# Weight-tile transposes moved behind the output product, the first FP4 block moved into the MX drain, and scale loads issued ahead of a store wait

### What does this kernel compute?

```python
def _mx_dequant(t):   # per block of 32 along the last dimension
    scales = jnp.maximum(max_abs / 448.0, 1e-30)
    q = (blocks / scales[..., None]).astype(jnp.float8_e4m3fn).astype(jnp.float32)
    return (q * scales[..., None]).reshape(rows, feat)
...
# L0 attention: scores are features x features
scaled = jnp.einsum('bsd,bse->bde', q, k) * scale
out = jnp.einsum('bde,bse->bsd', softmax(scaled, axis=1), v)
# L0 FFN (MX): mx_linear(x, w) = mx_dequant(x) @ mx_dequant(w).T, inner width 2048
out = mx_linear(silu(mx_linear(x, gate_w)) * mx_linear(x, up_w), down_w)
# L1 attention: decayed scan over the context, mean over time, layernorm(x + summary)
# L1 FFN (FP4): weights are table values times float16 scales per 128, inner width 1408
gate, up = split(x @ dequant_fp4(gate_up).T)
y = (silu(gate) * up) @ dequant_fp4(down).T
return y / sqrt(mean(y * y) + 1e-6)
...
x = x + tanh(g_xattn[0]) * L0_xattn(layernorm(x), ctx, ctx)
x = x + tanh(g_ffn[0]) * L0_ffn(layernorm(x), ...)
x = x + tanh(g_xattn[1]) * L1_xattn(layernorm(x), ctx, ...)
x = x + tanh(g_ffn[1]) * L1_ffn(layernorm(x), ...)
```

### Which lines change?

In the first attention, `turn_w` of a tick's second tile moves from between the two halves of the output product to behind the second half, and the high and low copies of that tile move from the end of that tick to the next tick, ahead of `w_absolute` on ScalarE and between `w_values` and `w_round` on VectorE. In the MX drain, the gate, up, scaling, silu and product of FP4's block 0 (group 0) go into the steps after the last unit, together with the decoding of block 8's values on VectorE; two residual additions move to the head of their steps. The scales of block 8 and the words of block 9 are issued when the last unit is reached, and the wait for the last x store comes after the scales of block 9.

```diff
 # first attention: scalar, vector, tensor
+            if at_tick(t - 2, 1) is not None:
+                w_high(at_tick(t - 2, 1))
             for k in (0, 1):
                 if at_tick(t, k) is not None:
                     w_absolute(at_tick(t, k), k)
...
-            if at_tick(t - 1, 1) is not None:
-                w_high(at_tick(t - 1, 1))
             if scored:
                 v_hi(n)
...
                     w_values(at_tick(t, k), k, t)
+            if at_tick(t - 2, 1) is not None:
+                w_low(at_tick(t - 2, 1))
             for k in (0, 1):
                 if at_tick(t, k) is not None:
                     w_round(at_tick(t, k), k)
...
-            if at_tick(t - 1, 1) is not None:
-                w_low(at_tick(t - 1, 1))
...
                 out(o, range(0, DB // 2))
-            if at_tick(t - 1, 1) is not None:
-                turn_w(at_tick(t - 1, 1))
...
                 out(o, range(DB // 2, DB))
+            if at_tick(t - 1, 1) is not None:
+                turn_w(at_tick(t - 1, 1))
 # MX steps: sync, tensor, scalar, vector
-            all_stored(sp)
             fp4_rest()
...
+                if u > NU + 1:
+                    fp4_early(u)
                 if 0 <= u - 3 < NU:
                     turn_h(u - 3)
+                if u == NU + 1:
+                    fp4_early(u)
                 if 0 <= u - 4 < NU:
                     down(u - 4)
...
-                fp4_early(u)
+                if u <= NU:
+                    fp4_early(u)
...
                     silu(u - 1)
+                if u > NU:
+                    fp4_early(u)
                 if 0 <= u - 3 < NU:
                     h_high(u - 3)
...
                     hidden(u - 1)
+                if NU < u <= NU + 2:
+                    add_y(visit_ending[u - 5])
+                if u > NU:
+                    fp4_early(u)
                 if 0 <= u - 3 < NU:
                     h_low(u - 3)
...
-                if u - 5 in visit_ending:
+                if u - 5 in visit_ending and not NU < u <= NU + 2:
                     add_y(visit_ending[u - 5])
 # FP4: sync (drain is NU, AHEAD is 8)
+            if u == drain:
+                for i in range(AHEAD * BCH, (AHEAD + 1) * BCH):
+                    load_scales(i)
+                load_words(AHEAD + 1)
         def rest():
-            load(1, 1)
-            load_summary(1)
-            for b in range(AHEAD, FB):
+            for b in range(AHEAD + 1, FB):
                 for i in range(b * BCH, (b + 1) * BCH):
                     load_scales(i)
-                    if i == b * BCH and b + 1 < FB:
-                        load_words(b + 1)
+                if b + 1 < FB:
+                    load_words(b + 1)
+                if b == AHEAD + 1:
+                    all_stored(sp)
+                    load(1, 1)
+                    load_summary(1)
 # FP4: vector; rest() leaves out what is done here for group 0, block 0
+            if u == drain + 1:
+                gate_group(0, 0, 0, 1)
+            if u == drain + 2:
+                gate_group(0, 0, 0, 2)
+                gate_group(0, 0, 0, 3)
+            if u == drain + 3:
+                for i in range(AHEAD * BCH, (AHEAD + 1) * BCH):
+                    weights(i)
+                product(0, 0, 0)
 # FP4: scalar; w_hi of block 8 now follows first_scaled of block 1 in rest()
+            if u == drain + 1:
+                first_scaled(0, 0, 0)
+            if u == drain + 2:
+                silu(0, 0, 0)
 # FP4: tensor
+            if u == drain + 1:
+                gate(0, 0, 0, (0, 1))
+            if u == drain + 2:
+                gate(0, 0, 0, (2, 3))
+            if u == drain + 3:
+                up(0, 0, 0)
```

More of the change, by code:

```diff
@@ L838, in sums_free @@
             eng.wait_ge(y_added, NV)
-        fp4 = fp4_ffn(nc, io, shared, m, place, overlay, c0_free, c2_free, all_down, first_group_stored, all_stored, banks_free, sums_free, out)
+        fp4 = fp4_ffn(nc, io, shared, m, place, overlay, c0_free, c2_free, all_down, first_group_stored, all_stored, banks_free, sums_free, NU, out)
         block = ctx.enter_context(nc.Block())
@@ L1288, in _, with fp4_ffn @@
             fp4_rest()
-def fp4_ffn(nc, io, shared, m, place, overlay, c0_free, c2_free, all_down, first_group_stored, all_stored, banks_free, sums_free, out):
+def fp4_ffn(nc, io, shared, m, place, overlay, c0_free, c2_free, all_down, first_group_stored, all_stored, banks_free, sums_free, drain, out):
     B = shared["summary"].shape[0]
@@ L1425, in first_group, with unless_drained, stage @@
         return stage
+    def unless_drained(body, b):
+        def stage(n, slot):
+            if b or not (isinstance(n, int) and n == 0):
+                body(n, slot, b)
+        return stage
     def sync(sp):
@@ L1650, in rest @@
             for b in range(FB):
-                stages.append(last_block(product, b))
-                stages.append((1, lambda n, slot, b=b: gate_group(n, slot, b, 1)))
-                stages.append((1, lambda n, slot, b=b: gate_group(n, slot, b, 2)))
+                lag, of_last = last_block(product, b)
+                stages.append((lag, of_last if b != 1 else unless_drained(product, 0)))
+                stages.append((1, unless_drained(lambda n, slot, b: gate_group(n, slot, b, 1), b)))
+                stages.append((1, unless_drained(lambda n, slot, b: gate_group(n, slot, b, 2), b)))
                 stages.append(last_block(h_part, b))
-                stages.append((1, lambda n, slot, b=b: gate_group(n, slot, b, 3)))
+                stages.append((1, unless_drained(lambda n, slot, b: gate_group(n, slot, b, 3), b)))
                 if b == 1:
                     stages.append((2, add_y))
-                stages.append((1, first_group(weights, b + AHEAD)))
+                if b:
+                    stages.append((1, first_group(weights, b + AHEAD)))
                 if b in between:
@@ L1793, in rest @@
             for b in range(FB):
-                stages.append((1, lambda n, slot, b=b: first_scaled(n, slot, b)))
+                stages.append((1, unless_drained(first_scaled, b)))
+                if b == 1:
+                    stages.append((1, first_group(w_hi, AHEAD)))
                 stages.append(last_block(h_part, b))
-                stages.append((1, lambda n, slot, b=b: silu(n, slot, b)))
+                stages.append((1, unless_drained(silu, b)))
                 if b == 0:
                     stages.append((2, squares_of))
-                stages.append((1, first_group(w_hi, b + AHEAD)))
+                if b:
+                    stages.append((1, first_group(w_hi, b + AHEAD)))
             run_pipeline(act.Fori, NG, U, 2, stages + [(0, x_part)], begin=1)
@@ L1882, in rest @@
             for b in range(FB):
-                stages.append((1, lambda n, slot, b=b: gate(n, slot, b, (0, 1, 2))))
+                stages.append((1, unless_drained(lambda n, slot, b: gate(n, slot, b, (0, 1, 2)), b)))
                 if b == 0:
@@ L1887, in rest @@
                     stages.append((1, lambda n, slot, b=b: down(n, slot, b - 2, halves[0])))
-                stages.append((1, lambda n, slot, b=b: gate(n, slot, b, (3,))))
+                stages.append((1, unless_drained(lambda n, slot, b: gate(n, slot, b, (3,)), b)))
                 if b == 0:
@@ L1895, in rest @@
                     stages.append((0, turn))
-                stages.append((1, lambda n, slot, b=b: up(n, slot, b)))
+                stages.append((1, unless_drained(up, b)))
             run_pipeline(pe.Fori, NG, U, 2, stages, begin=1)
```

### What does the profiler show before the change?

The page is one execution under the profiler, slowest core; times in us unless marked ns, Lnnn a source line. Parts: engine busy times, 40 slices in busy tenths (PEclk is TensorE's granted clock), DMA queues, the critical chain, the costliest instruction groups (busy, mean ns, idle before and its releaser), DMA issues.

```text
span 2153.3 us, 27276 instructions
## 1 busy us (share of the span) xinstructions
PE 2059.8 (96%) x9270; PEld 1661.7 (77%) x9270; DVE 1563.2 (73%) x2891; ACT 710.5 (33%) x1247; POOL 751.9 (35%) x807
## 2 busy tenths in 40 slices
PE   6888889999999999999999999997999999999997
PEld 4666668888888888888888888876888888878886
DVE  7888768878888887665666855666786776867854
ACT  6777623333333332221231121222323223223232
POOL 7778535544544554332342422332010110110100
PEclk9999999999999999999999999999999999999999
DMA  4544322222222222233333112332011011010000
GB/s 152 186 162 152 122 74 80 78 83 84 79 78 80 83 79 79 93 123 122 117 98 98 64 54 69 114 115 88 1 50 40 11 50 40 11 50 15 26 20 20
DMA packets 96846, 168.91 MB, mean 78 GB/s; under 512 B 9267, under 2 KB 21683, under 8 KB 96708
## 3 DMA queue, kind: packets, MB, share of 16 engines
q1 hardware_dynamic: 96708, 167.14, 23.2%
HBM read 112.54 MB, written 54.56 MB: 78 GB/s over the span
## 4 chain that ended last, share of the span: by engine, by line
PE 85%; DVE 2%; ACT 1%; issue 0%; DMA 0%; SPq 0%; POOL 0%; POOLq 0%; DVEq 0%; ACTq 0%
PE pUp L113 30%; PE pY L113 22%; PE pGate L113 16%; PE pGate L1820 5%; PE pHT L113 3%; PE pHT L989 3%; PE pXT L1820 2%; PE pXT L989 1%; PE pOut L113 1%; PE pXT L1872 0%; DMA fp_scales_bc<-in_fp_scales 0%; PE pScores L113 0%; DVE x3T_lo L1603 0%; DMA x_quantised<-x_after_attention 0%; ACT x3T_hi L1754 0%
## 5 line engine op out<-in xcount | busy, mean ns | idle before, releaser
L884 POOL TENSOR_TENSOR h_quantised<-h_quantised,h_rounders 128x512 f32<-128x512 f32 x128 | 151.8, 1186 | 535.5 <-DVE h_quantised L878 535.5
L1196 DVE TENSOR_TENSOR pUp<-h_quantised,pUp 128x512 f32<-128x512 f32 x128 | 88.6, 692 | 236.7 <-ACT h_quantised L1081 236.5
L113 PE MATMUL pY<-mx_w_hi,hT_hi 128*128 128x512 f32 x512 | 213.2, 416 | 3.2 <-DVE x_quantised L1226 3.2
L113 PE MATMUL pGate<-mx_w_hi,xT_hi 128*128 128x512 f32 x512 | 208.4, 407 | 4.1 <-DVE x_quantised L878 2.9
L113 PE MATMUL pGate<-mx_w_hi,xT_lo 128*128 128x512 f32 x512 | 203.3, 397 | 0.0
L113 PE MATMUL pGate<-mx_w_lo,xT_hi 128*128 128x512 f32 x512 | 203.2, 397 | 0.0
L113 PE MATMUL pUp<-mx_w_hi,xT_lo 128*128 128x512 f32 x512 | 202.3, 395 | 0.0
L113 PE MATMUL pY<-mx_w_hi,hT_lo 128*128 128x512 f32 x512 | 202.3, 395 | 0.0
L113 PE MATMUL pUp<-mx_w_hi,xT_hi 128*128 128x512 f32 x512 | 202.2, 395 | 0.0
L113 PE MATMUL pUp<-mx_w_lo,xT_hi 128*128 128x512 f32 x512 | 202.2, 395 | 0.0
L113 PE MATMUL pY<-mx_w_lo,hT_hi 128*128 128x512 f32 x512 | 202.0, 395 | 0.0
(11 more groups left out here) (216 smaller groups left out, 5057.1 us busy)
## 6 DMA issues: line engine op xcount, KB each, us to landing
w_tiles<-in_w_tiles SPq DMA_DIRECT2D x48, 256.0 KB, 3.1
xT_hi<-x_quantisedT_hi SPq DMA_DIRECT2D x48, 256.0 KB, 2.9
xT_lo<-x_quantisedT_lo SPq DMA_DIRECT2D x48, 256.0 KB, 3.7
x_quantised<-x_after_half_ffn SPq DMA_DIRECT2D x48, 256.0 KB, 2.6
x_tiles<-in_x SPq DMA_DIRECT2D x16, 512.0 KB, 3.8
ctx_tiles<-in_ctx SPq DMA_DIRECT2D x16, 512.0 KB, 5.8
ctx_transposed<-in_ctxT SPq DMA_DIRECT2D x16, 512.0 KB, 4.9
x_after_attention<-x_tiles SPq DMA_DIRECT2D x16, 512.0 KB, 3.0
```

The source lines that it names most:

```text
L113: mm = pe.matmul(out, stationary[a], moving[b], start=first and n == 0, stop=last and n == 2)
L884: pool.tensor_tensor(V_, V_, A_, ALU.subtract).then_inc(sub, 1)
L1196: dve.tensor_tensor(values, V[:, u % 2], values, ALU.mult).then_inc(h_ready, 1)
```

### How fast was the old version?

| what | value |
| --- | --- |
| time, median of 3 (lowest to highest) | 2155.02 us (2154.29 to 2158.73) |
| the profiled execution: its time, its span | 2155.07 us, 2153.3 us |
| mean granted TensorE clock | 0.984 |
| busy: PE | 2059.8 us, 96% |
| busy: DVE | 1563.2 us, 73% |
| busy: ACT, POOL | 710.5 us (33%), 751.9 us (35%) |
| PE busy in 200 to 250 us (first attention) | 42.27 of 50 us, granted clock 0.94 |
| PE busy in 1200 to 1250 us (MX) | 50.00 of 50 us, granted clock 1.00 |
| PE busy in 1450 to 1500 us (MX drain, start of FP4) | 36.85 of 50 us, granted clock 0.90 |

### What was predicted before the run?

TensorE, busy for 96% of the span, was taken to set the end, with VectorE's own list bounding the attention's gain. Attention 21 plus drain 12 gave 33 us, so 2155 - 33 = 2122 us; range 2112 to 2138 us.

### Did it help?

Faster: a run takes 1.0% less time than it did.

| | before | after |
| --- | --- | --- |
| median, lowest to highest | 2156.81 us (2154.29 to 2158.73) | 2134.05 us (2130.85 to 2138.03) |
| ratio after to before, 95% interval | | 0.9896 (0.9872 to 0.992) |
| the profiled execution: its time, its span | 2155.07 us, 2153.3 us | 2130.85 us, 2129.1 us |
| mean granted TensorE clock | 0.984 | 0.989 |

The change makes the kernel 22.8 us faster by the medians. TensorE has as many matmuls as before and DVE as many instructions: only their order has changed.

What follows compares the result with a forecast made beforehand.

Steps and rivals of the forecast that it cites:

- VectorE or the transfers eat most of the attention's gain: Case set for the top of the predicted range, 2138 us: most of the first attention's gain is lost.
- The drain, forecast 12 us: Between MX stage and FP4: 9.3 + 2.2 + about 1.0 + about 1, some 13 us, less 1, gives 12.
- TensorE's stop of 9.3 us at the start of FP4: Drain: TensorE idles 9.34 us behind ScalarE, behind block 8's decoding, which waits 6.60 us for scales; 9.3 us goes.
- The small gap of 2.2 us before the last down product: Drain: TensorE idles 2.22 us before the last down product; block 0's products fill it, gaining 2.2 us.
- the slower clock: Drain: matmuls ran slower after the long gap (first up product 4.01 us, later ones 2.72); about 1.0 us gained.
- The feared cost of 1 us: Drain: block 10's scales now queue behind the x load, taking 1 us off the gain.
- The attention, forecast 21 us: First attention: about 3.0 us in each of eight tick pairs, 24 us, taken as 21.
- VectorE's own list would be the limit: First attention: a tick pair can shrink by about 3.0 us before VectorE's own work bounds it.
- The row: First attention: timeline of one tick pair, where VectorE waited 2.52 and 0.44 us for the late output product.
- The deduction for the low copy in its new place: First attention: low copy now stands before the rounding that the output product awaits; 21 us taken instead of 24.
- The strongest way to the other side, 2165 us: Low copy delays rounding and output product about 3 us per tick pair, x load costs drain's gain; slower: 0.04.

### Why was the prediction right in direction and 10 us too good?

The kernel was forecast to gain 33 us, to 2122 us, in a range of 2112 to 2138; it gained 22.8 and took 2134.05 us. That is inside the range because its upper end was set for the case that "VectorE or the transfers eat most of the attention's gain", and a transfer did. The direction and the drain were right by their mechanism, the attention only in part, and the middle value was not.

The main cause of the 22.8 us, shown: TensorE no longer stands in two places, the drain between the MX and the FP4 stage, and the first attention. With only the drain's edits the kernel took 2141.3 us and with only the attention's 2142.5 us, against 2153.2 us for the kernel before on the same chip (ratios 0.9942 and 0.9957, that is 12.5 us with an interval of 8 to 16, and 9.3 us with 6 to 13). TensorE sets the end in both places and the MX stage between them did not change (1148.9 and 1148.8 us), so what TensorE stops losing ahead of it or behind it reaches the end.

**The drain, forecast 12 us: right.** TensorE's stop of 9.3 us at the start of FP4 was forecast to go, because it sat behind ScalarE, which sat behind decoding that waited 6.6 us for scales. It fell to 1.8 us. Moving the transfers alone, with no product moved, took it to 2.9 us and gained 3 to 11 us, so the late scales were most of that stop. The small gap of 2.2 us before the last down product went only with the moved products. From the last MX gate product to FP4's first down product the traces show 46.2 to 46.4 us in the three kernels with the old drain and 30.5 to 32.1 in the six with the new one. The 15.6 us between the traces before and after are 13.2 us less idle time of TensorE and 2.4 us of faster matmuls: the granted clock of the stretch was 0.89 before and 1.00 after. The forecast had put the slower clock at 1.0 us, so this term was too small. The 1.8 us stop that is left lies behind that stretch. The feared cost of 1 us, scales of block 10 behind the x load, does not show: the rest of FP4 took 656.6 us against 656.1. But that rest varies by 4 us between traces of the same FP4 code, so 1 us could not be seen.

**The attention, forecast 21 us: it gave about 9, and this is the step that failed.** The prediction took 3.0 us for each of eight tick pairs, the time that VectorE waited for the late output product in one of them, and said that from there VectorE's own list would be the limit. Two things were wrong with it.

- The limit was another. After the change a pair of ticks shrank by 1.1 us (31.4 to 30.3), not by 3.0. The transposed context arrives late: its load is issued behind the x load, which stands in the same queue until the store just issued has landed, about 3.1 us each time (31.1 us in ten loads from 60 to 220 us; 28.7 in ten before). ScalarE's wait for it rose from 5.6 to 13.3 us. With the context loads issued first, and nothing else altered in the changed kernel, the pair fell to 28.9 us and the kernel to 2123.7 us (ratio to before 0.9843 against the change's 0.9896, about 11 us better). The same swap in the kernel before gave nothing (0.9995), since there the output product came late too. Shorter softmax maxima on VectorE, 0.27 us off each of 64, gave the changed kernel nothing either (0.9898), and gave 4.2 us by the traces and 7.5 by the ratios when the loads were in the better order. So the expected gain was not absent but held up by a transfer, one that had not mattered while TensorE stood. Part of the 1.4 us that a pair lost to the late context is VectorE time: with the context late, GpSimd works on the low piece of the keys (`k_lo`) while VectorE takes its two maxima on the rounding values of the weight tiles, which then take 1.2 us in each pair where they take 0.56 with the context loads first.
- The row was the largest of its kind. VectorE waited 2.5 and 0.4 us for the output product in the one pair that was read. Over all eight pairs it was 13.7 us in the kernel before, 1.7 us a pair (total, times, longest):

```profile
DVE x_tiles L494 <- PE pOut L113: 13.7, 8, 2.5
```

With the loads out of the way the pair shrank by 2.5 us of the forecast 3.0, so this error was the smaller one. The total is not an exact price either: the whole stage was then 16.6 us shorter than before (271.5 against 288.1 us).

**The deduction for the low copy in its new place, ahead of the rounding: not shown.** The prediction took 3 us off the attention's 24 for it. Putting the high and low copies back to the end of their tick gave 2130.5 us, ratio 0.9871 (0.9848 to 0.9894), which overlaps the change's 0.9872 to 0.992, and the MX stage began at 279.7 us against 279.1. TensorE then waited less before the transposes and more before the output product, 28.1 us in both against 26.4.

**The strongest way to the other side, 2165 us,** had the rounding held up by 3 us in each pair. The output product does stand 1.6 to 2.1 us in most pairs behind the rounding (12.9 us in nine waits against 4.1 in six before), but the 16 us saved before the transposes outweigh that.

### What carries over to other kernels?

When a wait on the busiest engine is filled with other work, ask of every engine and queue what it had been doing in that time. A transfer that was just in time for the old pace is late for the new one, and an experiment on one suspect may show nothing until the nearer limit is gone: shorter softmax maxima gave nothing alone, and 4 to 8 us behind a better order of loads. In a queue that issues in order, put a load that must wait for a store's completion behind the loads that need not. And size a term from a wait's total and count, not from one row of the timeline.

### What did the runs show of the hardware?

**One small VectorE instruction got over four times longer.** The maximum on bf16 rounders (L516) took 0.28 us in the kernel before in most even ticks. After the change it comes while POOL (GpSimd) still works on `k_lo`:

```profile
94.56 2.54 POOL L322 TENSOR_TENSOR k_lo<-ctx_tiles,k_hi 128x512 fp32r<-128x512 f32 x2
...
96.01 1.25 DVE L516 TENSOR_SCALAR w_rounders<-w_rounders 128x512 bf16<-128x512 bf16 x1
97.29 0.69 DVE L518 TENSOR_TENSOR w_tiles<-pOut,w_rounders 128x512 f32<-128x512 f32 x1
97.90 0.28 DVE L516 TENSOR_SCALAR w_rounders<-w_rounders 128x512 bf16<-128x512 bf16 x1
```

It ended at 97.26 us, 0.16 us after POOL's second subtraction (97.10); the next one, with POOL idle, took 0.28 us again. The Trainium skill, SBUF — State Buffer, section "SBUF: two separate sides", says that VectorE in a two-port mode and GpSimd take turns at one shared port for a whole instruction; the row agrees. The trace does not name L516's mode. With the context loads issued first, POOL had ended `k_lo` by then (at 152.83 us, L516 starting at 153.30), and all twelve of these maxima in the even ticks from 66 to 212 us took 0.28 us again; no run kept everything else the same.

**The same stop cost different amounts of clock.** At the end of the attention TensorE stands for 6.2 us before the last batch's output, in both kernels. By the chain of waits, the two halves of this output product then took 4.38 and 2.86 us before the change, and after it:

```profile
256.74 5.46 PE pOut L113 x12
262.20 3.55 PE pCtxWeighted L701 x32
265.75 4.44 PE pOut L113 x12
```

The granted clock was 0.81 and 0.85 in the two halves of the stretch from 265 to 275 us before, and 0.58 and 0.76 in those of 258 to 268 us after; 2.7 us of the attention's gain were lost there in this execution. At full clock twelve such products take 2.79 us. The change is not the reason: of the ten traces of this case, four have 7.2 to 7.3 us for the two halves together, two with the old and two with the new place of the transposes, and six have 8.6 to 9.9, again of both kinds. The Trainium skill, TensorE: Matmul & The Clock Gate, section "What's actually happening", says of a kernel's start that the number of matmuls at the slower clock differs from run to run; these traces show the like behind a stop in the middle. The four executions of the changed kernel took 2130.85 and 2131.49 us with a mean granted clock of 0.989 and 0.988, and 2136.61 and 2138.03 us with 0.986 and 0.985, which fits, though no run was made to show that the clock is the reason.
